# Folding two heads' weights in row tiles of 64, a first norm with its own constants, selection over 128 rows, and new instruction lists

## The chip, the cores and the metric

The kernel runs on the 8 cores of one Trainium2 chip. Each core takes 8 of the 64 batches and computes its whole result alone, so that there is no exchange between cores. The metric is the device time in microseconds (us) of the slowest core.

## The reference

Input `x` is 64 batches of 64 tokens of width 128, `ctx` has the same shape. Four layers are added to `x` in turn, each behind a layer norm:

```
x += perceiver(ctx, LN(x))      # 16 heads of 64; keys and values over [LN(ctx), LN(x)] (128 rows), queries from LN(x)
x += expert_choice(LN(x))       # softmax over 8 experts, each expert takes its best 16 of 64 tokens, silu MLP
x += masked_attention(LN(x), ctx, ctx, group_prob, mask)   # 16 heads of 8
x += mixture(LN(x))             # 16 experts of 64, best 2 of them per token, gate/up/down, and a shared expert
```

The first layer has two norms in a row: `x` is normed, and its result is normed again with gain and shift (the latents), while `ctx` is normed once (the media).

## The kernel before

**Work and stages.** A core's 8 batches are two halves of 4. The perceiver (`pc`) treats both, in 16 slots of one batch and 8 heads each. The later stages exist once for each half: expert choice (`ec0`, `ec1`), masked scores and outputs (`as0`, `ao0`, `as1`, `ao1`), gate and up (`mg0`, `mg1`), and the mixture's rest (`mx0`, `mx1`). `kv` prepares keys and values of the masked attention, `mw` splits the mixture's weights into high and low parts, `awake` issues matmuls of zeros.

**Order of the work.** Nothing is planned at run time. `ORDER` (L1485 on) holds one list of steps for each of TensorE, ScalarE, VectorE and GpSimd, and the builder emits each engine's instructions in the order of its list, with semaphore waits in front. `pc:k` is part k % 5 of slot k // 5; `pc:-1` is the whole start (`tensor_start`, `scalar_start`, `vector_start`, `gpsimd_start`). Each engine runs its list strictly in order. SyncE issues all loads in `load_inputs`.

**The start (`pc:-1`).** Wq and Wk are folded: for each pair of heads one fp32 matmul (L340) multiplies the pair's Wq (128 rows, two heads of 64) with Wk laid out as 256 columns in which each head's 64 rows are filled and the other 64 are zeros; 8 pairs, 4 banks, 4 pieces of `wqk` of 384 KB each (`FOLDS = 4`). ScalarE (L436) writes the high part `A_hi`, VectorE (L519) the low part `A_lo`. Meanwhile VectorE takes mean and variance of the first half (L527, L530), GpSimd forms the reciprocal deviation (L603, L606) with two columns of the table `cols`, VectorE applies it to four batches (L536), TensorE transposes (L358, identity in `cols`), and the transposed rows are split into `kvT_hi` and `kvT_lo`. A query item (L316) is 6 matmuls of 256 columns for two heads; four of them stand in the start, the other twelve and 16 value items (L327) in the slots. In a slot all items of the slot stand together as part 1. The norm of the second half stands in parts of slots 0 to 2.

**A slot.** Scores (L377), their negative maximum on VectorE (L560), exponentials on ScalarE (L464), normalizing on GpSimd (L625), transposes (L393), product with the values in two column tiles of 64 (L406), and an output product (L421).

**The mixture.** The weights of the 16 experts of each token, in a high and a low part, are a tile of 2 x 16 values. It is transposed (L1381) into 32 rows `cwT`, and `sel`, a 0/1 matrix of 32 rows, spreads an expert's weight over its 64 features by a matmul with 32 rows and 256 columns (`spread`, L1406), 8 times for each half. `mw:2` copies `sel` (L1242), `mw:0` and `mw:1` copy `wg` and `wu` to their high parts (L1239), and GpSimd forms the low parts (L1248). Gate and up are 6 matmuls a block (L1290, 9 blocks a half), down is L1359. The late weights `wg`, `wu`, `sel`, `wd` are loaded when the perceiver has ended (`sp.wait_ge(pc.s_x, NT)`).

**Tables.** Where ScalarE's list goes from Exp to Silu or back, an ACT_TABLE_LOAD stands in between; the trace has 10 in all, the first of them ahead of the first copy (L436).

## Time and profile before

| what | value |
|---|---|
| median of 3 runs | 174.88 us (190.26, 174.88, 173.48) |
| the profiled execution's own time | 174.01 us |
| its span, slowest core (core 6) | 172.5 us |
| spans of the 8 cores | 169.2 to 172.5 us |
| PE / DVE / ACT / POOL busy | 91% / 58% / 55% / 27% |

The span runs from the first to the last instruction of a core; the execution's time has 1.5 us more around it. PE is TensorE, DVE VectorE, ACT ScalarE, POOL GpSimd, SP SyncE. Matmuls are pipelined, so an instruction's duration is longer than the distance to the next one; costs on TensorE are read from distances of starts, or from the chain of waits, whose pieces do not overlap. An fp32 matmul shows as two instructions.

### The profile page before, as it was taken

To read this page: it belongs to the slowest core of one execution; us is meant where nothing else is said; L and a number is where in the kernel's file an instruction comes from. 1 tells how busy PE (TensorE), PEld (TensorE's weight loads), DVE (VectorE), ACT (ScalarE), POOL (GpSimd) and SP (SyncE) were. 2 spreads that over 40 slices of the span, in tenths; PEclk is the share of its full clock that TensorE was granted. 3 is DMA by queue.
4 is the path that set the end of the run, shared out by engine and by line. 5 is a ranking of instruction groups with operands and counts; after the bars stand their busy time and mean duration, and the time that the engine had idled before them with its cause. 6 is when DMAs were issued, how large, how long until landed. Compare 5 with 4: busy or idle time off the path is not lost.

```text
span 172.5 us, 4467 instructions; the slowest of 8 cores (169.2 to 172.5 us)
## 1 busy us (share of the span) xinstructions
PE 156.3 (91%) x1358; PEld 125.7 (73%) x1358; DVE 99.4 (58%) x300; ACT 95.6 (55%) x336; POOL 47.1 (27%) x67
## 2 busy tenths in 40 slices
PE   5579799999999999999997699999899898999993
PEld 2268679999898989879896344697476466879882
DVE  1244699554783468773124458744717876666572
ACT  0056346839738642847761356876189996137400
POOL 0020442444343853213244302309720100200000
PEclk9956999999999999999999999999999999999999
DMA  5899970000000000000000292000000000000001
GB/s 110 193 338 343 348 264 0 2 4 0 4 0 0 6 4 0 4 0 4 0 4 0 63 311 74 0 0 4 0 0 6 2 0 0 4 2 0 0 4 61
DMA packets 3670, 9.30 MB, mean 54 GB/s; under 512 B 672, under 2 KB 1312, under 8 KB 3392
## 3 DMA queue, kind: packets, MB, share of 16 engines
q1 hardware_dynamic: 3648, 9.02, 16.9%
q8 instruction: 12, 0.20, 0.5%
q14 instruction: 10, 0.08, 0.1%
HBM read 8.76 MB, written 0.26 MB: 52 GB/s over the span
## 4 chain that ended last, share of the span: by engine, by line
PE 72%; DVE 11%; issue 7%; DMA 4%; POOL 2%; ACT 1%; SPq 1%; DVEq 1%; POOLq 0%; ACTq 0%
PE bank L1290 8%; PE bank L377 7%; PE bank L316 6%; PE bank L327 6%; PE bank L1359 5%; PE bank L406 5%; PE bank L841 4%; DMA wqk<-in_wqk 4%; PE bank L393 4%; PE bank L340 3%; PE bank L421 3%; PE bank L1406 2%; PE bank L860 2%; PE bank L1146 2%; PE bank L1042 2%
## 5 line engine op out<-in xcount | busy, mean ns | idle before, releaser
L625 POOL TENSOR_TENSOR pc_probs<-pc_exp,pc_exp_rsum 128x512 f32<-128x512 f32 x16 | 16.6, 1040 | 36.7 <-DVE pc_exp_rsum L567 36.7
L464 ACT ACTIVATE pc_exp<-bank,pc_neg_max 128x128 f32<-128x128 f32 x64 | 22.6, 374 | 4.5 <-DVE pc_neg_max L560 4.4
L377 PE MATMUL bank<-pc_kvT,pc_q 128*128 128x128 f32 x128 | 17.3, 280 | 1.2 <-DVE pc_q L498 1.2
L1068 ACT ACTIVATE at_exp<-bank,at_neg_max 128x64 f32<-128x64 f32 x64 | 16.5, 347 | 1.8 <-DVE at_neg_max L1080 1.4
L377 PEld LDWEIGHTS bank<-pc_kvT,pc_q 128*128 128x128 f32 x128 | 15.7, 191 | 2.3 <-issue 1.8
L560 DVE TENSOR_REDUCE pc_neg_max<-bank 128x4 f32<-128x512 f32 x16 | 11.0, 687 | 9.6 <-PE bank L377 9.1
L479 ACT ACTIVATE pc_probsT<-bank 128x512 f32<-128x512 f32 x16 | 9.6, 601 | 7.9 <-PE bank L393 7.9
L464 ACT ACTIVATION_READ_ACCUMULATOR pc_exp<-bank,pc_neg_max 128x1 f32 x64 | 13.7, 214 | 0.0
L498 DVE COPY pc_v<-bank 128x512 f32<-128x512 f32 x16 | 10.9, 680 | 4.8 <-PE bank L327 4.8
L1300 ACT ACTIVATE mg_silu<-bank 128x256 f32<-128x256 f32 x18 | 6.7, 379 | 11.1 <-PE bank L1290 8.4
L406 PE MATMUL bank<-pc_probsT,pc_v 128*64 128x64 f32 x256 | 10.9, 227 | 0.3 <-issue 0.2
L406 PEld LDWEIGHTS bank<-pc_probsT,pc_v 128*64 128x64 f32 x256 | 8.9, 137 | 2.8 <-issue 2.0
L1106 POOL COPY at_exp_rsum_channels<-at_exp_rsum 128x128 f32<-128x128 f32 x8 | 2.3, 291 | 30.4 <-DVE at_exp_rsum L1091 28.1
L1359 PE MATMUL bank<-wd,mx_hid 128*128 128x128 f32 x64 | 10.3, 288 | 0.1
L1471 DVE TENSOR_TENSOR mx_hid<-bank,mg_prod 128x256 f32<-128x256 f32 x16 | 6.8, 423 | 5.9 <-PE bank L1406 5.3
L393 PE MATMUL bank<-cols,pc_probs 128*128 128x128 f32 x64 | 9.8, 277 | 0.0
L498 DVE COPY pc_q<-bank 128x512 f32<-128x512 f32 x12 | 8.0, 682 | 3.0 <-PE bank L316 3.0
L488 ACT ACTIVATE pc_outT<-bank 128x256 f32<-128x256 f32 x16 | 6.2, 387 | 6.3 <-PE bank L406 6.3
L316 PE MATMUL bank<-pc_kvT_hi,pc_A_hi 128*128 128x256 f32 x32 | 9.4, 295 | 0.0
L1359 PEld LDWEIGHTS bank<-wd,mx_hid 128*128 128x128 f32 x64 | 8.3, 190 | 1.5 <-issue 0.8
L340 PE MATMUL bank<-wqk 128*128 128x256 f32 x16 | 6.7, 580 | 2.8 <-DMA wqk<-in_wqk 2.8
L316 PE MATMUL bank<-pc_kvT_lo,pc_A_hi 128*128 128x256 f32 x32 | 9.0, 282 | 0.0
(181 smaller groups left out, 398.7 us busy)
## 6 DMA issues: line engine op xcount, KB each, us to landing
w<-in_w SPq DMA_DIRECT2D x2, 1024.0 KB, 12.4
wqk<-in_wqk SPq DMA_DIRECT2D x4, 384.0 KB, 7.2
wg<-in_wg SPq DMA_DIRECT2D x1, 576.0 KB, 6.0
wu<-in_wu SPq DMA_DIRECT2D x1, 576.0 KB, 7.7
wd<-in_wd SPq DMA_DIRECT2D x1, 576.0 KB, 9.4
kv<-in_kv SPq DMA_DIRECT2D x2, 256.0 KB, 6.0
wv<-in_wv SPq DMA_DIRECT2D x1, 512.0 KB, 9.3
wout<-in_wout SPq DMA_DIRECT2D x1, 512.0 KB, 9.9
```

Source lines behind the costliest of these rows:

```text
L316: mm = pe.matmul(bank[:, e * 256:(e + 1) * 256], w[:, h, :], x[:, lat[0], lat[1]], start=(n == 0), stop=(n == 2))
L340: mm = pe.matmul(bank[r][:, k * 256:(k + 1) * 256], G["wqk"][:, pair, 0, :], G["wqk"][:, pair, 1:3].rearrange("p e d -> p (e d)"), start=T ...
L377: mm = pe.matmul(bank[c % 2][:, k * P:(k + 1) * P], self.q[:, b, h:h + 2, :], self.kvT[:, b, :], start=True, stop=True)
L393: mm = pe.transpose(self.t_bank(t)[:, k * P:(k + 1) * P], self.pn[t % 2][:, k, :], G["ident"])
L406: mm = pe.matmul(bank[4][e * DH0:(e + 1) * DH0, k * S:(k + 1) * S], self.v[o % 4][:, (2 * k + e) * DH0:(2 * k + e + 1) * DH0], self.pT[o % ...
L464: e = act.activation(self.ex[i][:, k, :], bank[i][:, k * P:(k + 1) * P], ACT.Exp, bias=self.nmax[i][:, k:k + 1], scale=-1.0, accum_out=sel ...
L498: dve.tensor_copy(dst, src).then_inc(self.s_qv_dve, 1)
L560: dve.tensor_reduce(self.nmax[c % 2][:], bank[c % 2][:].rearrange("p (k j) -> p k j", k=4), AX, ALU.min).then_inc(self.s_mx, 1)
L625: pool.tensor_tensor(self.pn[n % 2][:], self.ex[n % 2][:], self.rz[n % 2][:].unsqueeze(2).to_broadcast((P, 4, P)), ALU.mult).then_inc(self ...
L1068: e = act.activation(self.ex[i][:, j, :], bank[i][:, j * S:(j + 1) * S], ACT.Exp, bias=self.nmax[i][:, j:j + 1], scale=-1.0, accum_out=Non ...
L1290: mm = pe.matmul(bank[:, i * HT * P:(i + 1) * HT * P], w[name][:, cols], z[:], start=(n == 0), stop=(n == 2))
L1359: mm = pe.matmul(self.total[:, t * D:(t + 1) * D], hid[:, t * P:(t + 1) * P], self.G["wd"][:, m, :], start=(m == 0 and t == 0), stop=(m == ...
```

## The change

1. **Fold in row tiles.** `wqk` on the chip keeps two planes (Wq, Wk) and no zeros. Each head has a matmul of its own, 64 rows and 128 columns, on rows 0 to 63 or 64 to 127, into a bank of its own (bank 2r+e): 16 matmuls instead of 8, in two folds. The lower 64 rows come by two SyncE transfers of 256 KB, the upper 64 by four ScalarE transfers of 128 KB in runs of 512 B, issued as ScalarE's first instructions. Then ScalarE runs one Exp of one column.
2. **First norm.** Its constants are written by VectorE's memsets instead of coming from `cols`; GpSimd applies two of the four batches.
3. **Finer steps.** The start is split into steps `st:0` to `st:18`, a slot has 7 parts instead of 5 (each query item a part of its own), and items have counters apart for queries and values.
4. **Spread over 128 rows.** `parts` is 128 columns, of which GpSimd zeroes 96; the transpose gives 128 rows, `sel` is loaded four times into 128 rows, and L1406 has 128 rows.
5. **Lists.** All four lists are new. ScalarE's goes between Exp and Silu less often.

```diff
-FOLDS = 4
+FOLDS = 2
-    G.place("wqk", [P, NPAIR, 3, D], pieces=FOLDS)
+    G.place("wqk", [P, NPAIR, 2, D], pieces=FOLDS)
...
-    SLOTS, PARTS = NC0 + 4, 5
+    SLOTS, PARTS = NC0 + 4, 7
...
+    def fold(self, pe, r):
+        G = self.G
+        pe.wait_ge(G.loaded["wqk"][r], 48)
+        for k in range(4):
+            for e in range(2):
+                rows = slice(e * DH0, (e + 1) * DH0)
+                mm = pe.matmul(G.bank[2 * r + e][:, k * D:(k + 1) * D], G["wqk"][rows, 4 * r + k, 0, :],
+                               G["wqk"][rows, 4 * r + k, 1, :], start=True, stop=True)
+        mm.then_inc(self.s_fold, 1)
...
+        if k == 0:
+            for r in range(FOLDS):
+                pairs = slice(4 * r, 4 * r + 4)
+                for plane in range(2):
+                    act.dma_start(G["wqk"][DH0:P, pairs, plane, :], G.A["wqk"][DH0:P, pairs, 2 * plane, :]
+                                  ).then_inc(G.loaded["wqk"][r], 16)
+            act.wait_ge(self.s_half, 1)
+            act.activation(self.table[:], G.mhalf[:, 0:1], ACT.Exp)
...
-            pool.tensor_scalar(self.ve[:, part], self.mv[:, part, 1], G.col("var_mul"), G.col("var_add"), ALU.mult,
+            pool.tensor_scalar(self.ve[:, part], self.mv[:, part, 1], self.var[:, 0:1], self.var[:, 1:2], ALU.mult,
                                ALU.add).then_inc(self.s_rs, 1)
...
+            for b in range(half * HB + 2, (half + 1) * HB):
+                pool.tensor_scalar(G["kv"][:, b, :], G["kv"][:, b, :], self.mv[:, b, 0:1], self.rstd[:, b:b + 1],
+                                   ALU.subtract, ALU.mult).then_inc(self.s_lnp, 1)
...
-        self.sel = G.sb("mw_sel", [2 * E1, E1 * F1], FR, stack)
+        self.sel = G.sb("mw_sel", [P, E1 * F1], FR, stack)
-        self.cwT = sb("weightT", [2 * E1, HT * P], FR)
+        self.cwT = sb("weightT", [P, HT * P], FR)
+    def gpsimd(self, pool, k):
+        if k == 0:
+            pool.memset(self.parts[:, :, 2:], 0.0).then_inc(self.s_blank, 1)
...
     for r in range(FOLDS):
-        G.load(sp, "wqk", r, slice(2 * r, 2 * r + 2))
+        pairs = slice(4 * r, 4 * r + 4)
+        sp.dma_start(G["wqk"][0:DH0, pairs], G.A["wqk"][0:DH0, pairs, 0:2, :]).then_inc(G.loaded["wqk"][r], 16)
...
-    for name in ("wg", "wu", "sel", "wd"):
+    for name in ("wg", "wu"):
         G.load(sp, name)
+    for i in range(P // (2 * E1)):
+        sp.dma_start(G["sel"][2 * E1 * i:2 * E1 * (i + 1)], G.A["sel"]).then_inc(G.loaded["sel"][0], 16)
+    G.load(sp, "wd")
```

The lists where the prediction speaks of them, after the change (`st:a:b` is steps a to b):

```
tensor  "st:0:1 st:3 st:2 st:5:8 pc:0 st:4 pc:7 pc:5 pc:12 pc:1 pc:19:20 pc:14 ..."
tensor  "... awake:10 mx0:0 awake:3 as1:0 mx0:2 mg0:0 mg0:3 as1:2 mg0:6 mg0:9 as1:4 as1:9 mg0:12 mg0:15 mx0:10 ..."
scalar  "st:0:2 st:5 st:9 st:3 st:7 st:4 st:8 ... as0:1 ec1:3 as0:3 ec1:6 mw:0 as0:6:7 mw:1 as0:11:12 ec1:13 ...
         ec1:15 mw:2 ... mx0:1 as1:1 mg0:1 mg0:4 as1:3 mg0:7 mg0:10 mx0:5 as1:6:7 as1:11:12 mx0:10 as1:16:17 ..."
vector  "st:0:1 st:3 st:9 st:5:6 st:13 st:2 st:17 st:10 st:18 ... ec0:21 pc:137 ec1:0 ec0:22 ec1:1 ..."
gpsimd  "st:0:1 st:3 st:2 st:4:5 pc:7 pc:14 ..."
```

TensorE's `st:1`, `st:2` are the folds, `st:3`, `st:4` the transposes of the two halves, `st:5` to `st:8` the first query items. Before, the corresponding places read `mg0:0 mg0:3 as1:4` behind `as1:2`, `ec0:21:22 pc:99 ec1:0:1` on VectorE, and `mg0:1 mg0:4 mx0:5 as1:6:7 as1:11:12 mg0:7 mx0:10 mg0:10 as1:16:17` on ScalarE, which also had `mw:0` and `mw:1` behind `ec1:15` and `mw:2` behind `as1:1`.

## Rows read from the trace of the kernel before

**Rows 1.** The page's first part, POOL's costliest group, and spans of two cores

```profile
PE 156.3 (91%) x1358; PEld 125.7 (73%) x1358; DVE 99.4 (58%) x300; ACT 95.6 (55%) x336; POOL 47.1 (27%) x67
...
L625 POOL TENSOR_TENSOR pc_probs<-pc_exp,pc_exp_rsum 128x512 f32<-128x512 f32 x16 | 16.6, 1040 | 36.7 <-DVE pc_exp_rsum L567 36.7
...
core 3: 169.2 us, clock 0.999
core 6: 172.5 us, clock 0.980
```

**Rows 2.** Timeline of the start, core 6: start, duration, engine, line, idle before

```profile
7.58 1.10 PE L340 MATMUL bank<-wqk 128*128 128x256 f32 x4 [1.89 <-DMA wqk<-in_wqk]
8.18 0.34 POOL L603 TENSOR_SCALAR pc_ln_vareps<-pc_ln_meanvar,cols 128x4 f32<-128x4 f32 x1 [6.89 <-DMA cols<-in_cols]
...
8.77 1.28 ACT L436 ACT_TABLE_LOAD   x1 [8.77 <-PE bank L340]
9.55 2.04 PE L340 MATMUL bank<-wqk 128*128 128x256 f32 x4 [0.87 <-DMA wqk<-in_wqk]
```

**Rows 3.** The same stretch in windows: busy by engine, granted clock, DMA share, GB/s

```profile
9.00:10.00 1.00, 0.45 (x1) 0.48 (x2) 0.21 (x1) 1.00 (x1) 0.68 (x1) 0.50 0.90 310
14.00:15.00 1.00, 1.00 (x4) 0.82 (x3) 1.00 (x3) 0.67 (x2) 0.00 (x0) 0.50 0.98 333
16.00:17.00 1.00, 1.00 (x11) 1.00 (x10) 0.00 (x0) 0.89 (x2) 0.00 (x0) 1.00 1.01 298
```

**Rows 4.** Timeline of TensorE on core 3: the first query matmul

```profile
12.39 0.36 PE L316 MATMUL bank<-pc_kvT_hi,pc_A_hi 128*128 128x256 f32 x1
```

**Rows 5.** The chain of waits from 12 to 26 us, core 6: start, us, what

```profile
12.45 3.36 PE bank L340 x8
15.81 2.88 PE bank L316 x24
18.78 0.70 DVE pc_q L498
...
22.75 0.55 issue
...
25.06 0.68 DVE pc_v L498
```

**Rows 6.** The chain later: column tiles, and the steps around 95 us

```profile
57.68 0.88 PE bank L692 x16
...
93.91 1.01 DVE norm_z L172 x2
...
95.26 0.29 DVE resid L588
95.80 0.42 PE bank L1027 x2
```

**Rows 7.** Timeline of ACT: the weight copy and two of four table loads

```profile
126.01 1.04 ACT L1242 ACTIVATE mw_sel<-sel 32x1024 fp32r<-32x1024 f32 x1
...
136.74 1.28 ACT L1068 ACT_TABLE_LOAD   x1
```

**Rows 8.** Windows of 4 us, columns as in rows 3

```profile
132.00:136.00 4.00, 3.87 (x20) 2.34 (x19) 3.22 (x16) 3.97 (x16) 0.29 (x1) 1.00 0.02 4
136.00:140.00 4.00, 3.22 (x23) 2.05 (x23) 3.13 (x8) 3.97 (x18) 0.29 (x1) 1.00 0.01 2
```

**Rows 9.** The chain of waits around the spread, core 6

```profile
161.88 0.91 PE bank L1290 x6
162.79 0.44 PE bank L1359 x4
163.23 0.42 PE bank L1406 x2
163.66 0.64 PE bank L1359 x4
164.30 0.72 PE bank L1290 x6
```

More of the change, by code:

```diff
@@ L125, in place_inputs @@
     G.place("w2", [P, E0, 2, D])
+    G.parts = [G.sb(f"mx{half}_weight_parts", [P, HT, P // E1, E1]) for half in range(2)]
 def place_late_inputs(G, stack):
-    G.place("sel", [2 * E1, E1 * F1], F32, 1, stack)
+    G.place("sel", [P, E1 * F1], F32, 1, stack)
     G.place("wg", [P, BLOCKS * P], F32, 1, stack)
@@ L246, in slot_items, with slot_item @@
         return [("v", c, 0)] + [("q", *item) for item in q.get(c, [])]
+    @classmethod
+    def slot_item(cls, c, part):
+        at = {1: 0, 5: 1, 6: 2}.get(part)
+        items = cls.slot_items(c) if c < NC0 and at is not None else []
+        return items[at] if at is not None and at < len(items) else None
     @staticmethod
@@ L268, in copied, with done @@
     def copied(self, item):
+        if item[0] == "v":
+            return self.s_vc, item[1] + 1
         mine = self.copied_by_act(item)
-        n = sum(self.copied_by_act(x) == mine for x in self.items[:self.items.index(item) + 1])
-        return (self.s_qv_act if mine else self.s_qv_dve), n
+        n = sum(x[0] == "q" and self.copied_by_act(x) == mine for x in self.items[:self.items.index(item) + 1])
+        return (self.s_q_act if mine else self.s_q_dve), n
+    @staticmethod
+    def done(item):
+        return item[1] + 1 if item[0] == "v" else 8 * item[1] + item[2] + 1
     def item_before(self, item):
@@ L379, in tensor_slot @@
             mm.then_inc(self.s_s, 1)
-        if part == 1 and c < NC0:
-            for item in self.slot_items(c):
-                self.tensor_item(pe, item)
-            if c == 1:
-                self.transpose_kv(pe, 1)
+        item = self.slot_item(c, part)
+        if item is not None:
+            self.tensor_item(pe, item)
         t = c - 2
@@ L466, in scalar_slot @@
             e.then_inc(self.s_e, 1)
-        if part == 1 and c < NC0:
-            for item in self.slot_items(c):
-                if self.copied_by_act(item):
-                    self.scalar_item(act, item)
-            if c == 1:
-                self.kv_high(act, 1, 1)
-                self.kv_high(act, 1, 0)
+        item = self.slot_item(c, part)
+        if item is not None and self.copied_by_act(item):
+            self.scalar_item(act, item)
         t = c - 2
@@ L493, in vector_item @@
         kind, a, i = item
-        dve.wait_ge(self.s_qv, self.items.index(item) + 1)
+        dve.wait_ge(self.s_v if kind == "v" else self.s_q, self.done(item))
         if kind == "v" and a >= 4:
@@ L534, in apply @@
         dve.wait_ge(self.s_rs, 2 * half + 2)
-        for b in range(half * HB, (half + 1) * HB):
+        for b in range(half * HB, half * HB + 2):
             dve.tensor_scalar(kv[:, b, :], kv[:, b, :], self.mv[:, b, 0:1], self.rstd[:, b:b + 1], ALU.subtract,
@@ L567, in vector_slot @@
             dve.reciprocal(self.rz[r % 2][:], self.zsum[r % 2][:]).then_inc(self.s_rz, 1)
-        if part == 1 and c < NC0:
-            if c == 0:
-                self.fold_low(dve, 2)
-            for item in self.slot_items(c):
-                if not self.copied_by_act(item):
-                    self.vector_item(dve, item)
-            if c == 0:
-                self.apply(dve, 1)
-                self.fold_low(dve, 3)
-            if c == 1:
-                for kind in (1, 0):
-                    self.kv_copy(dve, 1, kind)
-            if c == 2:
-                for kind in (1, 0):
-                    self.kv_low(dve, 1, kind)
+        item = self.slot_item(c, part)
+        if item is not None and not self.copied_by_act(item):
+            self.vector_item(dve, item)
         t, _ = self.output_of(c)
@@ L1240, in scalar @@
         else:
-            self.G.wait(act, "sel")
+            act.wait_ge(self.G.loaded["sel"][0], 16 * P // (2 * E1))
             act.activation(self.sel[:], self.G["sel"][:], ACT.Copy).then_inc(self.s_sel, 1)
@@ L1340, in __init__ @@
         self.best = sb("best", [P, HT, 8])
-        self.parts = sb("weight_parts", [P, HT, 2, E1])
-        self.cwT = sb("weightT", [2 * E1, HT * P], FR)
+        self.parts = G.parts[half]
+        self.cwT = sb("weightT", [P, HT * P], FR)
         self.hid = [sb(f"hid{i}", [P, HT * P]) for i in range(2)]
@@ L1378, in tensor @@
         if k == 9:
+            pe.wait_ge(self.s_blank, 1)
             pe.wait_ge(*self.s_lo.at(1))
             for t in range(HT):
-                mm = pe.transpose(small[0:2 * E1, t * P:(t + 1) * P], self.parts[:, t].rearrange("p k e -> p (k e)"), ident)
+                mm = pe.transpose(small[:, t * P:(t + 1) * P], self.parts[:, t].rearrange("p k e -> p (k e)"), ident)
             mm.then_inc(self.s_ct.sem, 1)
```

191 lines of the change are left out of this document (104 added, 87 removed), and 66 rows, old and new, of the table ORDER.

## The prediction

> **What bounds the kernel now.** I read the list of cores first, then the page's busy shares, then the chain of waits from its start to its end, and last the timeline and the windows where the chain leaves TensorE. TensorE is busy for 91% of the span, no other engine for more than 58% [rows 1]. The reader is to see three kinds of stretch. (a) The start: core 6, the slowest, ends 3.3 us behind core 3 [rows 1], and its first query items start that much later: on core 3 the first one runs at 12.39 us, on core 6 the chain reaches them at 15.81 [rows 4, 5]. What is lost in the start is therefore still lost at the end, which says that nearly everything behind it is bound by TensorE's own work. (b) From 126 to 144 us ScalarE has no gap (3.97 of 4 us) while TensorE has some [rows 8]. (c) At the end the chain is TensorE alone, and there each spread by 32 rows costs more than its columns [rows 9].
>
> The sum is made against the profiled execution's 174.01 us (172.5 of span). The median shown, 174.88, is 0.9 higher, but of three runs one is at 190.26; the other two average 174.2, and I subtract from that.
>
> **Part 1, the fold and the first norm.** Before, the 16 fold instructions hold TensorE for 1.10, 2.04 and 3.36 us, 6.5 in all [rows 2, 5]. The first four ran at the high clock, the next ones took twice as long at a granted clock of 0.50, that is 1.2 GHz, after a wait of 1.89 us for `wqk` [rows 2, 3]. The new fold has twice the instructions at half the columns; if two heads run at once it takes half the time. No row shows row tiles. The nearest one is the column tiles of L692: 16 instructions of 128 columns in 0.88 us, 0.055 each [rows 6], where four untiled ones of 128 columns take 0.44, 0.11 each [rows 9]. So two at once is what I take, with "one after the other" (no saving) as the other bound.
> What is late next is the load. The second fold before began when 256 KB of `kv`, 74.5 KB of `cols` and two pieces of 384 KB had landed, 1,099 KB, at 9.55 us [rows 2]. Now the second fold needs `kv`, `cols` and 1,024 KB, 1,354 KB in all: 255 KB more at 310 GB/s [rows 3] is 0.8 us, so 10.35. It holds half the heads, for which the old kernel took 3.36 us at the low clock [rows 5]; two at once, 1.7, so that the first query item starts near 12.3 us instead of 15.81, 3.5 earlier. The copies of the first fold, the norm and the four transposes lie beside this: the norm no longer waits for `cols` (6.89 us of idle POOL [rows 2]), and the table load of 1.28 us, which stood between the first fold and its copy [rows 2], moves into the wait for the load. Neither is counted apart. But at 12.3 the clock is still low: it was 0.50 at 14 to 15 us and full at 16 to 17 [rows 3]. The 24 instructions of the first items take 2.88 us at the high clock, 0.12 each [rows 5]. If the clock rises at 15.4 as before, 13 of them take 0.24 and 11 take 0.12, ending at 16.7 against 18.7. **Gain 2.0 us**; bounds 0 (row tiles in a row, or the low clock for all) and 4 (high clock from 12.3 on).
>
> **Part 2, finer steps in the first slots.** Between 22.75 and 25.74 us the chain leaves TensorE for six pieces of DVE and issue, the first and the last of 0.55 and 0.68 us, 2.9 us in all, among them the four L536 of the second half, which stand in front of a value copy [rows 5]. In the new list two of them are on GpSimd, the second half's transposes stand ahead of the second scores, and query items stand between. The wait of 0.70 us for the last query copy before the first scores [rows 5] stays. I take a little over half of the 2.9: **gain 1.7 us**, bounds 0 and 2.9. The GpSimd instructions added (two times two of 128x128) have no row of that shape; they lie between L603, 0.34 us for 4 columns [rows 2], and L625, 1.04 us for 512 [rows 1]; I take 0.4, nearer to the first by its 128 columns. At 1.04 each pair would end 1.3 us later, which in the start the wait for the load covers (GpSimd is busy 27% [rows 1]).
>
> **Part 3, around 95 us.** The addition into the last tile of the residual (L588) ends at 95.55, and the next transposes, L1027, begin at 95.80 [rows 6]. It stood behind the apply of norm 3 on VectorE; now it goes ahead of that, into the wait for GpSimd's reciprocal deviation. The two applies end at 94.92 [rows 6], 0.88 us ahead of L1027, and some 0.2 of that is the way to TensorE and stays: **gain 0.7 us**, bounds -1 (ScalarE's copies of `wg` and `wu`, now among the exponentials of `as0`, hold these up) and 1.2.
>
> **Part 4, 126 to 148 us.** ScalarE is the bound here [rows 8]. Of four table loads of 1.28 us in this stretch two go, and the copy of `sel`, 1.04 us, moves ahead of it [rows 7]: 3.6 us less on ScalarE. Against that, `mg0:6` and `mg0:9` now stand ahead of the scores `as1:4`, so that the first exponentials wait for 12 more matmuls of gate and up, 1.43 us, and for two Silu more. Net some **1.9 us**, bounds 0 and 3.6. TensorE's work done early there is not lost.
>
> **Part 5, the spread.** Two L1290 instructions are 0.24 us (0.72 for six). The pair L1406 takes 0.42, and the four L1359 behind it 0.64 instead of 0.44 [rows 9]. So a group costs 0.42 + 0.20 - 0.24 = 0.38 us more than the same columns on 128 rows; there are 8 single ones in the first half and 4 pairs in the second. Seven of the 12 groups lie behind 148 us, where TensorE is the bound: **gain 2.7 us**, bounds 0 (the extra time has another cause) and 4.6 (all twelve). Added are three transfers of 128 KB, about 1.2 us at 310 GB/s [rows 3], hidden because the loads are issued when the perceiver ends, at 95.6, and `sel`'s reader ran at 126.01 [rows 6, 7], and GpSimd's two memsets, hidden by its idle time.
> The page "TensorEngine Tiling (Array Packing)" of the Trainium skill, section "Key Properties", says that a change of tiling mode drains TensorE; that would be the 0.38. But "TensorE: Matmul & The Clock Gate" of the Trainium skill, section "Why this matters for your kernels", has a single matmul of 32 rows take the same time as one of 128 rows, which speaks against any gain. By the first the sum stands, by the second it loses its 2.7; the row of 0.64 beside 0.44 is on the side of the first.
>
> **Sum:** 2.0 + 1.7 + 0.7 + 1.9 + 2.7 = 9.0; 174.2 - 9.0 = 165.2, said as **165.0 us**. A measurement of this kernel can tell about 2% from no change, here 3.5 us.
>
> **Rivals.**
> *The spread gains nothing.* If the extra time at L1406 comes from waiting for its inputs, the 2.7 stay: 167.8 us. For it: four pieces of one kind of timing can't tell a drain from a wait. Against it: in the pairs at the end nothing is waited for, and the loss shows on both sides of the pair [rows 9]. A chance of 0.08.
> *The start gives nothing.* Row tiles run one after the other, or the clock stays at 1.2 GHz through all query items: parts 1 and 2 shrink to about 0.7 together, 168.1 us. For it: no row of row tiles, and thinner work; against it: column tiles do overlap [rows 6]. A chance of 0.17.
> *The lists give it back.* New orders on four engines fit badly somewhere between 20 and 150 us, as where ScalarE's copy of `wg` (it waits for a load issued at 95.6) stands ahead of `as0`'s exponentials, and the exponentials of `as1` start later than reckoned: parts 2 to 4 give 0 instead of 4.3, 169.5 us; together with one of the others within 2% of before. A chance of 0.16.
> *Slower: the small runs land late.* The weights now come in 1,024 runs of 512 B and 512 of 1 KB instead of 512 of 3 KB, over two queues. The place is the wait in front of the folds, which every core has on its path. 1,099 KB were there by 9.55 us, 115 GB/s from the span's start [rows 2]. At a third of that rate 1,354 KB would take 35 us, the query items would start at 37 us instead of 15.8, and with the 7 us gained by parts 2 to 5 the kernel would take 174.2 + 21 - 7 = 188 us. It decides from a landing at 21 us on, where the query items start at 23, 7 us late; at 24.5 the kernel is slower by 2%. For it: the early rate is far below the 310 to 333 GB/s of later windows [rows 3], so that something other than bytes limits it. Against it: `wqk` loses a third of its bytes, and the transfers are issued on two engines. A chance of 0.05.
>
> **How the numbers follow.** The forecast's case has 0.54, its own range 162.5 to 167. The range of 8 in 10 takes in the first three rivals and stops short of the last: 161.0 to 170.5. Faster by over 2% (below 171.4): the forecast, both small rivals and most of the lists' case, 0.82. Within 2%: two rivals at once, or part of the lists' case, 0.12. Slower: the landing, and a mishap of the lists beyond what I reckon, 0.06.
>
> **What would show it.** In the changed profile: L603 starts near 6 us, not 8.18; the table load stands before 5 us; the 16 instructions of the second fold span about 1.7 us at a clock of 0.50 or 0.9 at 1.00 (3.4 or 1.8 if they don't overlap); the first L316 starts near 12.3 on the slowest core; the chain between 20 and 26 us is TensorE; ScalarE has 8 table loads instead of 10 and is done with `as1`'s exponentials some 2 us earlier relative to the first `mx0` transpose; two L1406 take 0.24 and four L1359 behind them 0.44. The prediction is wrong if the second fold starts behind 13 us, if L1406 keeps its 0.42, or if ScalarE's exponentials of `as0` show waits on `mw`.

## The result and the profile after

The changed kernel takes 175.66 us (median of 20 runs) against 174.37 for the kernel before on the same chip, a ratio of 1.008 with a 95% interval of 1.006 to 1.010: a little slower, and inside the 2% that count as no change. I had forecast 165.0.

The list of cores of the changed kernel, and the first part of its page:

```profile
core 3: 173.6 us, clock 0.961
...
core 6: 170.9 us, clock 0.980
```

```profile
PE 152.2 (88%) x1374; PEld 125.6 (72%) x1374; DVE 100.1 (58%) x300; ACT 92.9 (53%) x335; POOL 50.4 (29%) x73
```

TensorE is busy for 152.2 us where it was 156.3 [rows 1], but in a span that is 1.1 us longer (173.6 against 172.5, the slowest core of each): work went out, and idle time came in. Seven of eight cores have a mean clock under 0.995, before it was three.

The slowest core is only one of eight, and which one it is changes from run to run. So I compare the mean over the eight cores of one profiled execution each, between marks that both kernels have: the starts of the first query item, of the first scores, of the first transposes of the masked scores, and of the transposes of each half of the mixture, then the span.

```
us, mean of 8 cores     first    first    masked   mixture  mixture  span
                        query    scores   scores   half 1   half 2
                        item                               
before                  13.88    18.24    94.17    122.31   150.32   170.74
changed                 14.69    19.48    97.83    125.71   152.45   171.85
difference              +0.81    +1.24    +3.66    +3.40    +2.13    +1.11
```

Read by stretches: the start loses 1.2 us, from the first scores to the masked scores another 2.4 are lost, the masked scores gain 0.3, the first half of the mixture 1.3 and the rest 1.0.

**The start.** Timelines of the changed kernel's slowest core, 3: ScalarE, then TensorE.

```profile
1.06 2.65 ACTq L457 DMA_DIRECT2D wqk<-in_wqk  x4
3.81 1.28 ACT L460 ACT_TABLE_LOAD   x1 [3.81 <-issue]
```

```profile
9.14 2.08 PE L365 MATMUL bank<-wqk 64*128 64x128 f32 x16 [3.86 <-DMA wqk<-in_wqk]
11.15 1.12 PE L380 MATMUL bank<-cols,kv 128*128 128x128 f32 x4
13.39 2.08 PE L365 MATMUL bank<-wqk 64*128 64x128 f32 x16 [1.12 <-DMA wqk<-in_wqk]
15.40 0.58 PE L332 MATMUL bank<-pc_kvT_hi,pc_A_hi 128*128 128x256 f32 x1
15.78 0.41 PE L332 MATMUL bank<-pc_kvT_hi,pc_A_lo 128*128 128x256 f32 x1
```

The new fold (L365) does 16 instructions in 2.08 us. That is at a granted clock of 0.50, as the windows of the same core show:

```profile
9.00:10.00 1.00, 0.86 (x8) 0.89 (x10) 0.07 (x1) 0.00 (x0) 0.82 (x1) 0.50 0.99 277
...
16.00:17.00 1.00, 1.00 (x6) 1.00 (x6) 0.00 (x0) 0.17 (x1) 0.85 (x2) 0.50 0.93 310
18.00:19.00 1.00, 1.00 (x10) 1.00 (x9) 0.56 (x1) 0.23 (x1) 1.00 (x2) 0.90 1.11 283
```

TensorE waits 3.86 us ahead of the first fold (before: 1.89 [rows 2]) and 1.12 ahead of the second, the clock falls to 1.2 GHz and is full again only behind 18 us, so that the first query items take 0.21 us an instruction instead of 0.12 [rows 5]. Added up over the cores, TensorE spends 34 us at the low clock in the start, 10 more near 100 us and 7 near 142 us; before it was 13.6, 0 and 0.

The near 100 us part has a price that the same profile shows. From the masked scores to the mixture, the three cores (2, 3 and 7) with 3.4 us at 1.2 GHz take 28.7 to 28.8 us, the five others 27.3 to 27.7.

**From 20 us to 97 us.** All waits of TensorE on core 6 of the kernel *before* from its first scores to the masked scores, which the prediction does not show:

```profile
19.86 2.02 PE L377 MATMUL bank<-pc_kvT,pc_q 128*128 128x128 f32 x16 [1.19 <-DVE pc_q L498]
25.88 0.47 PE L327 MATMUL bank<-pc_wv_hi,pc_kvT_hi 128*128 128x512 f32 x1 [0.27 <-DVE pc_v L498]
75.02 0.20 PE L824 MATMUL bank<-cols,ec_place 16*128 16x16 f32 x1 [0.19 <-DVE ec_place L944]
91.37 0.69 PE L406 MATMUL bank<-pc_probsT,pc_v 128*64 128x64 f32 x16 [0.21 <-issue]
92.84 2.02 PE L421 MATMUL bank<-wout,pc_outT 128*128 128x128 f32 x16 [0.79 <-ACT pc_outT L488]
95.80 0.41 PE L1027 MATMUL bank<-cols,norm_z 128*128 128x128 f32 x2 [0.94 <-DVE resid L588]
```

Between 20 and 90 us there are two, 0.46 us in all. The chain of waits leaves TensorE for six pieces between 22.75 and 25.74, but TensorE itself works all the while on something that is not late. The changed kernel, core 3, has shorter waits of 0.44 (at 29.02 us), 0.29 and 0.18 us, and these (at its end the 0.79 is gone and the 0.94 is 1.75):

```profile
68.27 0.41 PE L849 MATMUL bank<-cols,norm_z 128*128 128x128 f32 x2 [0.69 <-DVE norm_z L173]
68.87 0.47 PE L343 MATMUL bank<-pc_wv_hi,pc_kvT_hi 128*128 128x512 f32 x1 [0.19 <-DVE pc_v L520]
90.59 0.69 PE L426 MATMUL bank<-pc_probsT,pc_v 128*64 128x64 f32 x16 [0.73 <-ACT pc_probsT L501]
...
98.98 0.41 PE L1066 MATMUL bank<-cols,norm_z 128*128 128x128 f32 x2 [1.75 <-DVE norm_z L173]
```

**The end.** The chain of waits of the changed kernel around the spread (L1446), to be read against [rows 9]:

```profile
165.63 0.72 PE bank L1329 x6
166.35 0.44 PE bank L1398 x4
166.79 0.24 PE bank L1446 x2
167.03 0.45 PE bank L1398 x4
```

The pair of L1446 takes 0.24 instead of 0.42, the four L1398 behind it 0.45 instead of 0.64: 0.37 us of a pair's cost are gone, where 0.38 was forecast. By the Trainium skill, "TensorEngine Tiling (Array Packing)", section "Key Properties", a change of tiling mode drains TensorE; these four rows agree, though a spread that stands singly lost far less (see x4).

### The profile page after: what moved, and what is told of

Same layout as the page of the kernel before. It is cut to its first block, busy times and chain, and to the rows that moved or that the text cites. A ratio compares the mean times of both kernels' runs of the same rounds, so it can differ in the third digit from the quotient of the medians.

```text
span 173.6 us, 4516 instructions; the slowest of 8 cores (170.4 to 173.6 us)
## 1 busy us (share of the span) xinstructions
PE 152.2 (88%) x1374; PEld 125.6 (72%) x1374; DVE 100.1 (58%) x300; ACT 92.9 (53%) x335; POOL 50.4 (29%) x73
## 3 DMA queue, kind: packets, MB, share of 16 engines
q1 hardware_dynamic: 3760, 8.36, 17.2%
## 4 chain that ended last, share of the span: by engine, by line
PE 58%; ACT 12%; issue 8%; DVE 8%; DMA 6%; POOL 3%; ACTq 1%; POOLq 1%; DVEq 0%
PE bank L399 7%; PE bank L332 7%; PE bank L343 6%; DMA wqk<-in_wqk 6%; PE bank L426 5%; ACT at_exp L1107 5%; PE bank L1329 4%; PE bank L441 4%; PE bank L413 3%; PE bank L1398 3%; PE bank L793 2%; PE bank L1081 2%; ACT pc_exp L490 2%; ACT L1457 1%; PE bank L1206 1%
## 5 line engine op out<-in xcount | busy, mean ns | idle before, releaser
L510 ACT ACTIVATE pc_outT<-bank 128x256 f32<-128x256 f32 x16 | 6.2, 389 | 12.7 <-PE bank L426 12.6
L332 PE MATMUL bank<-pc_kvT_hi,pc_A_hi 128*128 128x256 f32 x32 | 10.3, 323 | 0.4 <-DVE pc_q L520 0.4
L1349 DVE TENSOR_TENSOR mg_prod<-bank,mg_silu 128x256 f32<-128x256 f32 x18 | 7.5, 421 | 4.1 <-ACT mg_silu L1339 4.0
L1398 PE MATMUL bank<-wd,mx_hid 128*128 128x128 f32 x64 | 9.3, 278 | 0.5 <-DVE mx_hid L1511 0.5
L332 PE MATMUL bank<-pc_kvT_lo,pc_A_hi 128*128 128x256 f32 x32 | 9.6, 299 | 0.0
L332 PE MATMUL bank<-pc_kvT_hi,pc_A_lo 128*128 128x256 f32 x32 | 9.6, 298 | 0.0
L1081 PE MATMUL bank<-kv_keys_by_pair,at_queries 128*128 128x512 f32 x16 | 8.5, 615 | 0.5 <-ACT at_exp L1107 0.5
## 6 DMA issues: line engine op xcount, KB each, us to landing
w<-in_w SPq DMA_DIRECT2D x2, 1024.0 KB, 13.6
```

The source lines that it names most:

```text
L332: mm = pe.matmul(bank[:, e * 256:(e + 1) * 256], w[:, h, :], x[:, lat[0], lat[1]], start=(n == 0), stop=(n == 2))
L1081: pe.matmul(bank[b % 2][:], self.qx[:, b].rearrange("p j s -> p (j s)"), kv.kx[:, mine].rearrange("p j s -> p (j s)"), start=True, stop=False)
L1398: mm = pe.matmul(self.total[:, t * D:(t + 1) * D], hid[:, t * P:(t + 1) * P], self.G["wd"][:, m, :], start=(m == 0 and t == 0), stop=(m == ...
```

## The experiments

All times are medians; the ratio is to the kernel before, run alongside in the same batch. There are four batches, x, y, z and w, each on a chip of its own. The kernel before took 174.4 us beside the changed kernel, but 174.1, 174.0, 173.9 and 173.7 in the four batches. So across batches it is the ratios that can be compared; 0.001 of ratio is 0.17 us. The columns behind the ratio are means over the eight cores of one profiled execution, at the marks named above. "Low clock" is the time at 1.2 GHz, summed over the eight cores.

### Lists and code apart

Step names of the old lists were translated into the new, finer steps; nothing else was changed.

```
x1  changed code,   ORDER = old lists                          (all four engines)
x2  changed code,   ORDER = old up to as0:0, new from there on
x3  changed code,   ORDER = new up to as0:0, old from there on
x4  kernel before + sel on 128 rows, parts of 4 x 32 columns, two memsets
```

x1: 

> The changed code (fold in row tiles, its loads, the first norm, the spread over 128 rows) with the four lists of before, translated into the finer steps. Theory A, the lists give the gain back: the start still loses about 1.2 us to the load, the spread gains 2.7 or more, so the time is 171.5 to 173 us where before is 174.4. Theory B, the lists are harmless and the start is what costs: as the changed kernel, 175 to 176 us.

x2: 

> The changed code, lists of before up to the end of the perceiver and expert choice of half 0, new lists from the scores of half 0 on. Theory A with the loss in the early lists: the 2.4 us lost between the first scores and the first masked-attention transposes go, about 173.3 us. Theory B: 175 to 176.

x3: 

> The changed code, new lists up to the end of the perceiver, lists of before from the scores of half 0 on. If the late lists give back what the spread gains (late stages 2.3 us shorter in the trace where the spread alone would give 2.7 to 4.6): 173.5 to 175. If the late lists are what made the 2.3 us: 176 to 178.

x4: 

> The kernel before with nothing but the spread over 128 rows (lists of before, two memsets put in). Theory A: the 32-row matmuls cost 0.38 us a group, seven groups on the path or more: 171.0 to 171.9 us where before is 174.4. Rival, the extra time moves elsewhere: within 0.5 us of before.

```
      us       ratio (95%)                 query  scores  masked  half 1  half 2  span
x1    174.33   1.002 (0.999 to 1.004)      14.69  19.79   95.69   123.85  151.59  171.15
x2    173.38   0.995 (0.992 to 0.998)      14.81  19.84   95.72   125.04  151.57  170.99
x3    177.15   1.018 (1.015 to 1.022)      14.35  19.20   97.53   126.70  154.45  173.99
x4    173.08   0.995 (0.992 to 0.997)      13.56  17.91   94.05   122.19  149.91  169.51
```

With the new late lists the new early ones cost 2.3 us (175.66 against x2), with the old late ones 2.8 (x3 against x1). The late ones gain 0.9 (x2 against x1) and 1.5 (175.66 against x3). The spread by itself gains 1.0 (0.5 to 1.4). The rest of the new code (fold, loads, first norm) costs 1.2 (x1 against x4), all of it ahead of the first scores, which come 1.9 us later. x2 came out as its Theory A had it and x3 as its second case. x1 and x4 lie between the two cases that each had, since the spread alone gains less than either had assumed.

Why the spread gains 1.0 and not 2.7: TensorE's waits in the last stretch of x4, core 4. Before, this stretch had none.

```profile
156.10 0.36 PE L1291 MATMUL bank<-mg_zT_hi,mw_wg_high 128*128 128x256 f32 x1 [0.26 <-DVE mg_prod L1311]
...
162.56 0.68 PE L1360 MATMUL bank<-wd,mx_hid 128*128 128x128 f32 x4 [0.26 <-DVE mx_hid L1473]
...
164.21 1.18 PE L1360 MATMUL bank<-wd,mx_hid 128*128 128x128 f32 x8 [0.19 <-DVE mx_hid L1473]
```

The mixture is 0.3 us shorter in its first half and 0.8 in its second. Both come out of TensorE's start-to-start times, waits taken apart, as means over the eight cores. In the second half its work is 1.5 us less, which is 0.38 for each of the four pairs, and 0.7 us is given back to VectorE, whose products are late next. In the first half its work is only 0.7 us less for seven spreads that stand singly, 0.1 each and not 0.38, and 0.5 us of that goes into longer waits. So the price of a pair does not hold for a single spread.

### The start

```
y1  = x2 with                 -WARM = 9        +WARM = 17
y2  = x2 with the four wqk transfers taken from ScalarE, and on SyncE:
        sp.dma_start(G["wqk"][0:DH0, pairs], ...)
+       for plane in range(2):
+           sp.dma_start(G["wqk"][DH0:P, pairs, plane, :], ...)
z1  = y2 with WARM = 15, tensor: "st:3 awake:3 st:2 awake:2 st:5 ... awake:3 as0:0"
y3  = x4 with the new lists from as0:0 on
z2  = y3 with WARM = 17
w3  = the changed kernel, its own lists, with the edits of z1
```

y1: 

> This is the changed kernel with the old lists up to the perceiver's end and the new ones behind (173.38 us before), and 17 instead of 9 matmuls of zeros ahead of the first fold, so that TensorE has no gap of 3 to 4 us there. Theory A (the start lost time because TensorE idles before the folds and the granted clock then falls to 0.50 for folds and query items): no window of 0.50 before 20 us on any core, the first scores 1.0 to 1.5 us earlier than 19.84 (mean of the cores), time 172.0 to 172.6. Rival B (the start is bound by the loads and by the copies behind the folds, the clock only fills waits): the clock is 1.00 but the first scores stay within 0.4 us of 19.84, time 173.0 to 173.8. Rival C (the added matmuls hold the folds up): first fold later, time 174 or more.

y2: 

> Same base (173.38 us), with all six transfers of the query and key weights issued by SyncE behind the first half of the inputs; ScalarE issues none. Theory D (two queues fetching at once delay the first inputs, 5.28 us instead of 4.35 at the first statistics, and 2.65 us of ScalarE's issuing delays its table load): the first statistics at 4.0 to 4.4 us, the first fold no later than before, first scores 0.3 to 0.8 us earlier, time 172.6 to 173.1. Rival E (the pieces are bound by the number of runs or by bytes, whoever issues them, and four more issues on one queue come one after the other): statistics earlier, but the folds 0.5 us or more later, time 173.4 to 174.5.

z1: 

> The one-queue kernel (172.36 us) with 15 instead of 9 matmuls of zeros ahead of the first fold, 3 more behind the first transposes, 2 ahead of the first query items and 3 ahead of the scores' first transposes near 95 us. Theory A (both theories of the start hold and add up: each idle stretch of TensorE is followed by low clock, and the two queues delay the first inputs): no low clock on any core before 20 us nor near 100 us, first scores at 17.9 to 18.4 us (mean of the cores; 18.68 in the one-queue kernel), time 171.0 to 171.7, the fastest so far. Rival B (the gains of the clock and of the one queue are the same microsecond twice): 172.0 to 172.6. Rival C (matmuls of zeros stand in the way of work that is ready): above 172.6.

y3: 

> The kernel before with the 128-row spread (173.08 us) and the new lists from the masked scores on; start, first slots and perceiver as before. Theory F (the gain of the late lists, 1.0 to 1.6 us, is independent of the start): 171.4 to 172.2 us, the fastest of all. Rival G (the late lists gained only by making good the later start of the changed kernel, through slack on ScalarE): 172.8 to 173.3 us.

z2: 

> The kernel before with the 128-row spread and the new late lists (172.84 us), and 17 instead of 9 matmuls of zeros ahead of the first fold. Its low clock stood on 3 cores of 8 in the start, for 13.6 us over all cores. If the clock theory is right for the old start too: low clock gone or halved, 172.1 to 172.6. If the new fold of two heads at once is worth something once the clock is held, this one stays above the all-held kernel by 0.5 us or more; if the new start code is worth nothing, both are within 0.4 us. If the matmuls of zeros hold up the old first fold, which began between 5.4 and 8.1 us: 173.0 or more.

w3: 

> The changed kernel with its own lists, all six transfers of the query and key weights on SyncE, 15 instead of 9 matmuls of zeros ahead of the first fold, 3 behind the first transposes, 2 ahead of the query items, 3 ahead of the masked scores' first transposes. In the hybrid with old early lists the same edits took 173.4 to 171.5 us. If the start's loss is the same thing in the changed kernel: 173.4 to 174.2, first scores at 17.8 to 18.3 instead of 19.5 us (mean of the cores). If the new lists make use of an earlier start less well: 174.3 to 175.2.

```
      us       ratio (95%)                 query  scores  span     low clock: start, near 100
x2    173.38   0.995 (0.992 to 0.998)      14.81  19.84   170.99   51, 17
y1    172.00   0.990 (0.986 to 0.994)      14.00  19.14   169.39   17, 0
y2    172.36   0.990 (0.987 to 0.993)      14.06  18.68   169.21   20, 14
z1    171.50   0.985 (0.982 to 0.988)      13.57  17.94   168.35   3, 3
y3    172.84   0.993 (0.990 to 0.996)      14.01  18.38   168.70   14, 7
z2    171.74   0.988 (0.983 to 0.992)      13.86  18.14   168.62   0, 3
w3    172.17   0.991 (0.988 to 0.994)      12.99  17.61   169.25   0, 0
```

Theory A holds in the main: eight matmuls of zeros more bridge the wait for the load, two thirds of the low clock go, and the time is in its range. Two of its signs missed. The scores come 0.7 us earlier and not 1.0 to 1.5, and the low clock was to go on every core, but on five it only came later, behind the gap between the transposes and the second fold (at 12.5 to 14.5 us). Core 3 of y1, where it stayed at 1.00:

```profile
4.38 3.44 PE L351 MATMUL bank<-zero 128*128 128x512 bf16 x11
9.06 1.16 PE L365 MATMUL bank<-wqk 64*128 64x128 f32 x16 [1.23 <-DMA wqk<-in_wqk]
10.15 0.71 PE L380 MATMUL bank<-cols,kv 128*128 128x128 f32 x4
12.29 1.16 PE L365 MATMUL bank<-wqk 64*128 64x128 f32 x16 [1.44 <-DMA wqk<-in_wqk]
```

At the high clock the fold of half the heads takes 1.16 us, 0.07 an instruction. With one queue the time is lower than Theory D had said and the scores come 1.2 us earlier, but its reason was only half right. By the mean of the cores, the first statistics move little (4.2 to 4.6 us in the five kernels with one queue, 4.3 to 4.7 in all others with the new loads but the changed kernel's own profile, 5.3). What moves is the landing of the weights: the first fold starts at 8.2 us instead of 8.9 and the second at 11.3 instead of 12.4 (means of the cores, y2 and x2), and in z1, w3 and w4 it is much as in y2 (8.2 to 8.5 and 11.3 to 11.5). Rival E is out. z1 adds the two: nearly no low clock, 171.5 us, the fastest of all. Its ratio is 0.985 beside 0.990 for y1 and y2, which is little more than their noise; by the mean spans the gain is 1.0 and 0.9 us.

z2 is the measure of the new fold. Its old fold at the high clock, core 0:

```profile
7.10 1.10 PE L341 MATMUL bank<-wqk 128*128 128x256 f32 x4
9.41 1.10 PE L341 MATMUL bank<-wqk 128*128 128x256 f32 x4 [1.22 <-DMA wqk<-in_wqk]
...
11.35 2.12 PE L341 MATMUL bank<-wqk 128*128 128x256 f32 x8
13.35 0.35 PE L317 MATMUL bank<-pc_kvT_hi,pc_A_hi 128*128 128x256 f32 x1
```

The old fold takes 4.3 us, the new one 2.3: two heads do run at once. But with the clock held z2 and z1 differ by 0.2 us in time and in the scores' start. Counted over the eight cores up to the first query item, from TensorE's first instruction on, z1 has 1.7 us less of folding by distances of starts (2.25 against 4.0), and 1.4 us more of waits and of the zeros that fill them (8.9 against 7.5). What the fold saves is waited for. That the late lists gain only by making good a late start (rival G) is neither shown nor excluded by y3: 172.84 beside 173.08 for x4 (ratios 0.993 and 0.995), inside G's range, but with 0.8 us less in the mean span, where F wanted 171.4 to 172.2. w3 fell below its forecast: in the changed kernel with its own lists, holding the clock and one queue are worth 3.0 us by the ratios (1.008 to 0.991) and 2.6 by the mean spans. The medians differ by 3.5, but the kernel before was 0.7 us faster in that batch. Not one core had a moment of low clock; two of the eight:

```profile
core 0: 168.8 us, clock 1.000
core 1: 170.2 us, clock 1.000
```

### Where the early lists lose

```
y4  changed kernel, new lists to 61 us (kv:0), old order to as0:0, new lists
z3  the same with the cut at 28 us (slot 3)
z4  old order to 61 us, new lists from there on
w2  changed kernel, tensor: "pc:80 pc:91 ec0:2 pc:71" for "pc:80 ec0:2 pc:71 pc:91"
w4  = w3 + w2 + scalar: kv:0 ahead of ec0:13
w5  = z1, seven query items and the value items ahead of them parted by one step
```

y4: 

> The changed kernel with its new lists up to about 61 us (before the transposes of the context keys), from there to the perceiver's end the old order, and the new lists behind. With old lists all the way to the perceiver's end it took 173.38 us, with new ones 175.7. Theory H (the loss sits between 61 and 97 us, where the new lists put the context keys' pieces and ScalarE's copies of Silu and exponentials in front of the probabilities): 173.0 to 173.8. Rival I (the loss sits in the slots from 19 to 61 us, where score parts stand several slots ahead and wait for VectorE's maxima): 175.2 to 176.0. In between, both have a share.

z3: 

> The changed kernel with its new lists up to about 28 us (start and first slots, the finer steps of part 2), the old order from there to the perceiver's end, and the new lists behind. With the old order from the start it took 173.38 us (first scores to last addition into the residual 75.3 us), with new lists to 61 us 178.3 (80.0 us). Theory J (the finer steps in the first slots gain what I forecast, and the loss is all in the steady slots): 172.0 to 173.0, and 74 to 75 us for that stretch. Rival K (they gain nothing or lose here already): 173.4 to 175; above 175.5 would put most of the loss before 30 us.

z4: 

> The changed kernel with the old order from the start to about 61 us and the new lists from there on, the perceiver's end and the way into the masked scores included. Old all the way to the perceiver's end: 173.38 us; new all the way: 175.7. Theory H2 (the slots before 61 us carry the loss, and new lists behind them are good or neutral): 172.8 to 173.8 us, and 0.6 us from the last addition to the first transposes of the scores. Rival I2 (the new order behind 61 us, whose chain leaves TensorE for ScalarE at 81 to 88 us and which waits 1.1 us more at the first transposes of the scores, carries at least half): 174.5 to 176. If both halves alone are worse than both together (178.3 and here above 175.7), the lists fit only as a whole, and the junction is what costs.

w2: 

> The changed kernel (175.7 us) with one step moved in TensorE's list: the scores of slot 13 (8 matmuls) stand ahead of the transposes of the choice's norm, where TensorE waited 0.70 us for VectorE's norm apply and then 0.19 us for a value copy. Theory L (this wait is part of the new lists' loss): the wait goes or falls under 0.2 us and the time falls by 0.5 to 0.9, to 174.8 to 175.2. Rival M (the wait only moves to the next value copy or to the probabilities): the sum of TensorE's idle time between the first scores and the masked scores stays at 4.3 us, time 175.5 to 175.9.

w4: 

> The two before together, and ScalarE's copy of the pair mask moved ahead of the choice's Silu pieces, out of the stretch where TensorE waits 0.74 us for the transposed probabilities. If the named waits and the start add up: 172.6 to 173.4 us, still 1 us above the same kernel with the old early lists (171.5), the rest being TensorE's own longer work (0.8 us) in the finer order. If they do not add up: 173.5 to 174.5.

w5: 

> The all-held kernel with the old early lists (171.5 us), in which seven query items are parted from the value items they follow, by one step of scores, transposes or probabilities in TensorE's list. No instruction is added. Theory N (each change between the items' matmuls and the others costs TensorE 0.08 to 0.17 us: a first item matmul takes 0.31 instead of 0.23 us or 0.20 instead of 0.12, so that the finer steps cost 0.8 us by themselves): 0.6 to 1.2 us more, 172.1 to 172.7, and TensorE's work between the first scores and the masked scores up by as much with its idle time unchanged. Rival O (the longer first matmuls are only the record's view of a pipeline that was ahead): no change, 171.3 to 171.8.

```
         us       ratio (95%)               first scores to masked scores: all, TensorE idle
changed  175.66   1.008 (1.006 to 1.010)    78.4, 4.3
x1       174.33   1.002 (0.999 to 1.004)    75.9, 2.7
y4       178.29   1.023 (1.020 to 1.025)    80.5
z3       180.16   1.036 (1.031 to 1.041)    82.2, 6.8
z4       176.16   1.010 (1.007 to 1.014)    78.6, 4.7
w2       175.19   1.010 (1.007 to 1.012)    78.3, 3.9
w3       172.17   0.991 (0.988 to 0.994)    78.3, 3.6
w4       172.92   0.994 (0.991 to 0.997)    78.4, 2.8
z1       171.50   0.985 (0.982 to 0.988)    75.9, 2.0
w5       172.68   0.993 (0.991 to 0.996)    77.7, 3.1
```

The last two columns are in us, means of the eight cores; a wait under 0.15 us counts as work. In z1, w3, w4 and w5 the three matmuls of zeros ahead of the masked scores fill about 0.7 us that would else be idle.

The three hybrids failed as a way to locate the loss: y4 and z3 cost more than either whole list and z4 as much as the new one, and the traces of z3 and z4 show that the joint costs. In z3, core 0, TensorE comes to three value items in a row at the joint and waits ahead of each:

```profile
32.28 0.47 PE L343 MATMUL bank<-pc_wv_hi,pc_kvT_hi 128*128 128x512 f32 x1 [0.94 <-DVE pc_v L520]
...
34.16 0.47 PE L343 MATMUL bank<-pc_wv_hi,pc_kvT_hi 128*128 128x512 f32 x1 [0.94 <-DVE pc_v L520]
```

In z4 1.0 us of idle time stands at the joint (keys' copies, at 54.4 us on core 0). Ahead of its joint z3 shows what part 2 is worth: 0.7 us idle in the first slots where the old lists have 0.55. That is no gain.

What names the loss is the sum of TensorE's start-to-start times, changed kernel against x1: 1.65 us more idle and 0.8 more work. The idle time is 0.69 for the choice's norm and 0.19 behind it, 0.55 for the probabilities behind the Silu's table load, 0.29 and 0.18 early; at the end 1.93 against 1.94, see below. Of the work, 0.45 us is in the query items (L332, 9.4 us for 72 instead of 9.0): six of them stand behind another kind of matmul in the new list, none in the old. The value items (L343) also show 0.45 us more, but 0.33 of that only moved to them from the matmul that now stands ahead of one (L721, 0.53 instead of 0.86 us), and fewer of them are parted than before, 13 and not 15. The rest of the 0.8 us is spread over many lines, and I can't name it. Core 1 of z1, a query item behind a value item, and of w5, one behind probabilities:

```profile
36.14 0.39 PE L343 MATMUL bank<-pc_wv_lo,pc_kvT_hi 128*128 128x512 f32 x1
36.37 0.28 PE L332 MATMUL bank<-pc_kvT_hi,pc_A_hi 128*128 128x256 f32 x1
36.49 0.28 PE L332 MATMUL bank<-pc_kvT_hi,pc_A_lo 128*128 128x256 f32 x1
```

```profile
37.21 0.69 PE L426 MATMUL bank<-pc_probsT,pc_v 128*64 128x64 f32 x16 [0.44 <-ACT pc_probsT L496]
37.83 0.39 PE L332 MATMUL bank<-pc_kvT_hi,pc_A_hi 128*128 128x256 f32 x1
38.05 0.28 PE L332 MATMUL bank<-pc_kvT_hi,pc_A_lo 128*128 128x256 f32 x1
```

From the first start to the second it is 0.12 us in z1 and 0.22 in w5. Over w5 L332 takes 9.9 instead of 9.0 us for the same 72 instructions, all work 0.7 us more (theory N; O is out), and the idle time rises by 1.1 as well, for value copies and probabilities that now come late. So the 1.2 us that w5 lost in time (1.5 by the ratios) are not the change-over alone. w2 took its wait out (idle 4.3 to 3.9), but its ratio is 1.010 beside 1.008 for the changed kernel, and its mean span is the same (171.9 and 171.8): the 0.5 us less of its median is the batch, and a gain is not shown. w4 has 0.7 us less idle time than w3 and is no faster (0.994 and 0.991, one batch). On two of its cores the clock fell again: at 17.8 us on core 4 and 18.2 on core 7, right at the first scores, for 3.4 us, and there the stretch takes 79.1 us where no other core takes over 78.3. On the other six it is only 0.1 us shorter than in w3, so that most of what the waits gave went elsewhere; I don't know where.

## Why the prediction was wrong

**Part 1, forecast 2.0 gained, lost 1.2.** Two heads do run at once and the table load stands before 5 us, as forecast; the fold of half the heads took 2.08 us at the low clock and 1.16 at the high one, where I had 1.7 and 0.9. The step that failed is "what is late next is the load", where I let the first fold start as early as before, priced the landing for the second by its bytes alone (255 KB, 0.8 us), and kept the clock's course ("if the clock rises at 15.4 as before"). The first fold started at 8.6 to 9.6 us instead of 5.4 to 8.1, 2.2 us later in the mean. The second queue is 0.7 us of that (y2 against x2). The fold also needs 512 KB of `wqk` at once and not 384, which at the 310 GB/s of the sum is 0.4 us by my estimate; the rest is not explained, and smaller runs are untested. And TensorE, with nothing to do for 3 to 4 us, fell to the low clock in the start on six cores instead of three. The second fold began at 12.6 us in the mean (11.7 to 13.4), not 10.35, and on core 3 behind the 13 us that I had named as the sign against me. GpSimd's first step of the norm, which I wanted near 6 us, began at 8.3 there and at 6.8 in the mean of the cores (7.8 before). y1 shows the clock as a cause by itself, y2 the queue, z1 and w3 both together. The clock had been a fixed curve in my sum; it is an outcome of the schedule. The Trainium skill, "TensorE: Matmul & The Clock Gate", section "Part 1: The HAM clock gate", has the slow clock as the default state, which activity releases; the granted clock agrees: it stayed at 1.00 through the start on three cores of y1 and on all eight of w3, and fell on seven of x2's.

**Part 2, forecast 1.7, got nothing, and the lists around it cost 2.4.** The failed step is "the chain leaves TensorE for 2.9 us", taken as time that could be gained. TensorE was idle for 0.27 us in that stretch. A chain through other engines says what was last to be ready, not that the bound engine stood still. The bound should have been 0.3 us. The GpSimd applies, priced at 0.4 us each, took 0.8. I had not priced at all that finer steps part the query items (0.1 us each time, six times), and that an order without slack leaves TensorE waiting when VectorE or ScalarE has something long in front.

**Part 3, forecast 0.7, got 0.** Core 1 of the changed kernel, TensorE and VectorE:

```profile
93.48 1.95 PE L441 MATMUL bank<-wout,pc_outT 128*128 128x128 f32 x16
97.18 0.41 PE L1066 MATMUL bank<-cols,norm_z 128*128 128x128 f32 x2 [1.75 <-DVE norm_z L173]
```

```profile
93.75 0.42 DVE L1001 TENSOR_TENSOR resid<-bank,resid 128x256 f32<-128x256 f32 x1 [1.41 <-PE bank L909]
...
95.54 0.29 DVE L606 TENSOR_TENSOR resid<-bank,resid 128x128 f32<-128x128 f32 x1 [0.49 <-PE bank L441]
...
96.43 0.60 DVE L173 TENSOR_SCALAR norm_z<-resid,norm_meanvar,norm_rstd 128x128 f32<-128x128 f32 x2
```

The addition does go ahead of the apply. But the transposes need both, and in TensorE's new list the choice's output (L909) stands between the last probabilities and the last L441. That fills the old 0.79 us wait for `pc_outT` and makes norm 3 as much later: 0.79 + 0.94 + 0.21 before, 1.75 + 0.18 after. I had looked at VectorE's order and not at what feeds it.

**Part 4, forecast 1.9, got 0.9 to 1.5.** Eight table loads instead of ten, and ScalarE busy for 3.65 and 3.55 of 4 us in the windows of [rows 8]. The last exponential of `as1` ends 17.2 us behind the first transposes of the mixture, where it was 18.4: 1.2 us earlier, and not some 2. From the mixture's first half to its second the new late lists gain 1.0 (changed kernel against x3), 1.2 (x2 against x1) and 1.5 us (y3 against x4). The mechanism was right, the size inside its bounds; in the whole time y3 shows only 0.2 us against x4.

**Part 5, forecast 2.7, got 1.0** (0.5 to 1.4). The 0.38 us of a group are right for a pair; the step that was mis-sized is "seven of the 12 groups" at that price. Only the four pairs saved it, 1.5 us; a single spread saved about 0.1. And I took TensorE's work for time because it had no wait there before: with it faster, VectorE's `mg_prod` and `mx_hid` became late for 0.7 us.

**Rivals.** "The start gives nothing" (0.17) and "the lists give it back" (0.16) came about together and each worse than I had it, the first by way of the clock and not by row tiles in a row. Both had nothing as their floor, and so had four of my five parts, though two of these lost: that is why the range ended at 170.5. And my own reading (a), that nearly everything between the start and 126 us is TensorE's own work, left no 1.7 us for part 2 to win; I did not hold the one against the other.

A version that beats both: z1, 171.5 us, 1.5% under the kernel before (ratio 0.982 to 0.988), with the old early lists, the new late ones, the spread, one queue and a held clock. z2, with the old start, is within 0.3 us of it.

**The stretch from the masked scores to the mixture** takes 28.5 to 29.3 us in the mean where old early and new late lists meet, 29.2 in x3, 27.9 in the changed kernel and 28.1 before. Much of this is the clock near 100 us. In x3 the six cores on which it fell take 29.3 to 29.6 us and the two others 28.1, as before. Without a fall the changed kernel takes 27.3 on most cores, and the old early with the new late lists (y1, y2, y3, z1, z2) 28.2 to 28.6 on most.

**Still open:** why the new late lists are worth 0.8 us in this stretch behind the new early ones and nothing behind the old, what becomes of the wait that w4 took out, and what delays the first fold beyond the second queue.

## What to carry to other kernels

Before pricing a new order, list the idle time of the engine that bounds the kernel, wait by wait: this sum is all that a better order can give back, however often the chain leaves that engine. Whatever makes TensorE's work shorter ahead of a load makes its wait longer, and a wait can cost the clock of what follows; a few matmuls of zeros in the gap (0.9 us by the ratios of x2 and y1) were worth more here than the halved fold (0.2 between z1 and z2). A price read from one place, here a pair of spreads, holds for the places that look the same. Steps that share a kind of matmul are worth keeping together, and an order made for a whole kernel can't be judged by halves.

## What the hardware showed that I had not expected

- The fold in row tiles of 64 runs two instructions at once in either clock: 16 of 128 columns in 1.16 us at 2.4 GHz and 2.08 at 1.2 GHz.
- The first item matmul behind another kind of work starts its successor 0.20 to 0.22 us later instead of 0.12 (256 columns), or 0.31 instead of 0.23 (512 columns), with no wait in the trace.
- The same six transfers of weights landed about 1 us earlier when SyncE issued all six (second fold at 11.2 to 11.5 us, mean of the cores) than with four of them from ScalarE (12.0 to 12.6).
- The clock fell again near 100 us on three cores of the changed kernel and on six in x3, on none in the kernel before, x1, x4, y1, w3 and w4, on one in z1 and z2 and on two in w5. Matmuls of zeros do not decide it alone: x1 and x4 have no more of them than the kernel before, and w5 has three right ahead of that place. Where it fell for 3.4 us, the stretch cost 1.0 to 1.5 us more on that core (changed kernel, x3, w2, z4).
